# Cross-attention block on eight cores: both modalities' value weights split into high and low parts, two normalisations on ScalarE, and a new order of calls

## The diff under test

1. `SPLIT_VO` holds both modalities, so that the first one's value product is three fp32r passes as well. ScalarE makes four more `hi_vo`, GpSimd four more `lo_vo`.
2. The second half of `x` and both contexts are normalised by ScalarE (scale and bias of an activation) and no longer by VectorE. The bias is the mean's negative (VectorE, `minus_x`, `minus_ctx`) times the reciprocal deviation (GpSimd, `shift_x`, `shift_ctx`).
3. The calls of all four engines stand in a new order. The lists are shown in part; what follows on VectorE and GpSimd, and at the end of the other two, is moved by a few places in the same manner.

```diff
-        SPLIT_VO = [(1, e) for e in range(EC)]
+        SPLIT_VO = [(m, e) for m in (0, 1) for e in range(EC)]
...
             key_term(0)
+            turn_z2(0)
             joined_weights(1, 2)
-            turn_z2(0)
             turn_z2(1)
             joined_weights(1, 3)
             scores(0)
             scores(1)
+            project(2)
             row_terms()
-            project(2)
             turn_z2(2)
+            turn_z2(3)
             key_term(1)
-            turn_z2(3)
             row_term_columns()
             project(3)
             output_weights(0)
             scores(2)
-            turn_probs(0)
             scores(3)
             output_weights(1)
+            turn_probs(0)
+            output_weights(2)
+            context(0)
             turn_probs(1)
-            output_weights(2)
+            turn_probs(2)
             output_weights(3)
-            turn_probs(2)
-            context(0)
             context(2)
+            context(1)
             turn_probs(3)
-            context(1)
+            output(0)
+            constant_row(0)
             context(3)
-            constant_row(0)
-            output(0)
+            constant_row(1)
             output(1)
-            constant_row(1)
             output(2)
             turn_y(0)
+            turn_y(1)
             output(3)
-            turn_y(1)
             turn_y(2)
             linear(0)
...
             def hi_vo(m, e):
                 act.wait_ge(vo_loaded[m][e // 2], 16)
                 act.wait_ge(M_full, 2 * DC)
+                act.wait_ge(bias_products, 2 * EC)
                 if m:
                     act.wait_ge(u_sums, 6)
                 copy(vo_hi[m][:, e, :], vo[m][:, e, :]).then_inc(vo_hi_done[m][e], 1)
+
+            def norm_x(b):
+                act.wait_ge(x_nb_done, 1)
+                for i, n in enumerate(range(b * T, (b + 1) * T)):
+                    copy(z1[:, n, :], x_in[:, n, :], scale=x_rstd[:, n:n + 1], bias=x_nb[:, i:i + 1]).then_inc(z1_ready, 1)
+
+            def norm_ctx(m):
+                act.wait_ge(ctx_nb_done, m + 1)
+                for n in range(TILES):
+                    copy(z2[:, m, n, :], z2[:, m, n, :], scale=ctx_rstd[:, m, n:n + 1],
+                         bias=ctx_nb[:, m, n:n + 1]).then_inc(z2_ready, 1)
 
...
             bias_product(0, 0)
+            hi_z1(0, 0)
             bias_product(0, 1)
+            hi_z1(0, 1)
             bias_product(0, 2)
-            hi_z1(0, 0)
-            hi_z1(0, 1)
             hi_z1(0, 2)
             hi_z1(0, 3)
             hi_M(0, 0)
...
             hi_M(0, 2)
             hi_M(0, 3)
             query_product(0, 0)
+            bias_product(0, 3)
             query_product(0, 1)
-            bias_product(0, 3)
             query_product(0, 2)
             query_product(0, 3)
+            norm_x(1)
             hi_z1(1, 0)
             hi_z1(1, 1)
             hi_z1(1, 2)
             hi_z1(1, 3)
+            norm_ctx(0)
             bias_product(1, 0)
             bias_product(1, 1)
+            bias_product(1, 2)
+            bias_product(1, 3)
+            evict_z2(0)
             evict_t(0)
             evict_t(1)
-            bias_product(1, 2)
-            evict_z2(0)
             evict_z2(1)
             hi_M(1, 0)
+            hi_vo(0, 3)
             hi_M(1, 1)
-            bias_product(1, 3)
-            query_product(1, 0)
             hi_M(1, 2)
             hi_M(1, 3)
+            query_product(1, 0)
             query_product(1, 1)
             query_product(1, 2)
             query_product(1, 3)
+            hi_vo(0, 2)
+            norm_ctx(1)
+            hi_vo(0, 1)
+            hi_vo(0, 0)
             row_terms()
+            evict_z2(2)
+            hi_vo(1, 2)
             hi_vo(1, 0)
-            hi_vo(1, 1)
-            evict_z2(2)
-            exp(0)
-            hi_vo(1, 2)
             hi_fc(0)
             evict_z2(3)
             hi_vo(1, 3)
-            normalise(0)
-            evict_probs(0)
+            hi_vo(1, 1)
             hi_fc(1)
             hi_WA(0)
+            exp(0)
+            normalise(0)
             exp(1)
+            hi_WA(1)
+            evict_probs(0)
+            hi_fc(2)
+            exp(2)
             normalise(1)
-            exp(2)
-            hi_WA(1)
+            normalise(2)
+            hi_WA(2)
+            hi_c(0)
             exp(3)
-            hi_WA(2)
-            normalise(2)
-            hi_fc(2)
             evict_probs(1)
+            evict_probs(2)
             hi_fc(3)
-            evict_probs(2)
             hi_WA(3)
             normalise(3)
+            hi_c(1)
             hi_row(0)
+            hi_c(2)
+            evict_probs(3)
             hi_row(1)
...
+            def minus_x(b):
+                dve.wait_ge(x_stats, (b + 1) * T)
+                nc.vector.tensor_scalar(x_nm[:], x_mv[:, b * T:(b + 1) * T, 0], -1.0, None, ALU.mult).then_inc(x_nm_done, 1)
+
+            def minus_ctx(m):
+                dve.wait_ge(ctx_stats, (m + 1) * TILES)
+                nc.vector.tensor_scalar(ctx_nm[:, m], ctx_mv[:, m, :, 0], -1.0, None, ALU.mult).then_inc(ctx_nm_done, 1)
 
...
             x_moments(1)
+            minus_x(1)
             ctx_moments(0)
-            norm_x(1)
+            minus_ctx(0)
             lo_z1(1, 0)
             lo_z1(1, 1)
             lo_z1(1, 2)
             lo_z1(1, 3)
+            key_term(0)
             ctx_moments(1)
-            key_term(0)
-            norm_ctx(0)
             output_row(0, 0)
+            minus_ctx(1)
             output_row(0, 1)
             output_row(0, 2)
+            lo_M(1, 0)
             output_row(0, 3)
-            lo_M(1, 0)
             lo_M(1, 1)
             lo_M(1, 2)
             lo_M(1, 3)
             output_row(1, 0)
+            output_row(1, 1)
+            linear_row(0)
             row_max(0)
-            norm_ctx(1)
+            row_terms()
             row_max(1)
             key_term(1)
-            output_row(1, 1)
             evict_t(2)
-            row_terms()
+            linear_row(1)
+            evict_t(3)
             output_row(1, 2)
             exp_biases(0)
+            output_row(1, 3)
+            lo_WA(0)
...
+            def shift_x(b):
+                pool.wait_ge(x_nm_done, 1)
+                pool.wait_ge(x_rstd_done, b + 1)
+                nc.gpsimd.tensor_tensor(x_nb[:], x_nm[:], x_rstd[:, b * T:(b + 1) * T], ALU.mult).then_inc(x_nb_done, 1)
+
+            def shift_ctx(m):
+                pool.wait_ge(ctx_nm_done, m + 1)
+                pool.wait_ge(ctx_rstd_done, m + 1)
+                nc.gpsimd.tensor_tensor(ctx_nb[:, m], ctx_nm[:, m], ctx_rstd[:, m], ALU.mult).then_inc(ctx_nb_done, 1)
+
...
             rstd_x(0)
             rstd_x(1)
+            shift_x(1)
             sum_bias_products(0)
             rstd_ctx(0)
+            shift_ctx(0)
             sum_products(0)
+            sum_bias_products(1)
             rstd_ctx(1)
-            sum_bias_products(1)
+            shift_ctx(1)
+            lo_vo(0, 3)
             sum_products(1)
+            lo_vo(0, 2)
+            lo_vo(0, 0)
+            lo_vo(0, 1)
             lo_vo(1, 0)
             lo_vo(1, 2)
             lo_vo(1, 1)
...
```

More of the change, by code:

```diff
@@ L117, in build @@
         ctx_ve, ctx_rstd = sb("ctx_ve", [P, 2, TILES]), sb("ctx_rstd", [P, 2, TILES])
+        x_nm, x_nb = sb("x_nm", [P, T]), sb("x_nb", [P, T])
+        ctx_nm, ctx_nb = sb("ctx_nm", [P, 2, TILES]), sb("ctx_nb", [P, 2, TILES])
         y_bn, y_mv = sb("y_bn", [P, TILES, 6]), sb("y_mv", [P, TILES, 2])
@@ L187, in build @@
         z1_ready = sem("z1_ready")
+        x_nm_done, x_nb_done, ctx_nm_done, ctx_nb_done = sem("x_nm_done"), sem("x_nb_done"), sem("ctx_nm_done"), sem("ctx_nb_done")
         ctx_bn_done, ctx_stats = sem("ctx_bn_done"), sem("ctx_stats")
@@ L694, in _ @@
             hi_vo(1, 3)
-            normalise(0)
-            evict_probs(0)
+            hi_vo(1, 1)
             hi_fc(1)
             hi_WA(0)
+            exp(0)
+            normalise(0)
             exp(1)
+            hi_WA(1)
+            evict_probs(0)
+            hi_fc(2)
+            exp(2)
             normalise(1)
-            exp(2)
-            hi_WA(1)
+            normalise(2)
+            hi_WA(2)
+            hi_c(0)
             exp(3)
-            hi_WA(2)
-            normalise(2)
-            hi_fc(2)
             evict_probs(1)
+            evict_probs(2)
             hi_fc(3)
-            evict_probs(2)
             hi_WA(3)
             normalise(3)
+            hi_c(1)
             hi_row(0)
+            hi_c(2)
+            evict_probs(3)
             hi_row(1)
[L714 to L717, removed]
             constant_row(0)
             hi_c(3)
+            constant_row(1)
             centre_y(0)
-            constant_row(1)
+            centre_y(1)
             hi_y(0)
-            centre_y(1)
             centre_y(2)
             hi_y(1)
+            hi_y(2)
             centre_y(3)
-            hi_y(2)
             hi_y(3)
```

(49 more changed lines are left out.)

## The program it belongs to

```python
def _cma(x1, x2, ln1_g, ln1_b, ln2_g, ln2_b, Wq, bq, Wk, bk, Wv, bv, Wo, bo):
    x1n = _ln(x1, ln1_g, ln1_b)
    x2n = _ln(x2, ln2_g, ln2_b)
    q = x1n @ Wq + bq
    k = x2n @ Wk + bk
    v = x2n @ Wv + bv
    attn = softmax(einsum('bqe,bke->bqk', q, k) * E ** -0.5)
    return einsum('bqk,bke->bqe', attn, v) @ Wo + bo
...
output = out_a + out_v + text
residual = output
return _ln(output, ln_g, ln_b) @ fc_W + fc_b + residual
```

## Where the time went without the edit

| from the page | value |
|---|---|
| profiled execution: time, span of the slowest core | 98.58 us, 96.8 us |
| span of the eight cores | 95.9 to 96.8 us |
| TensorE matmuls (PE): busy, share of the span | 91.5 us, 95% |
| weight loads (PEld) | 74.8 us, 77% |
| VectorE (DVE) | 56.6 us, 58% |
| ScalarE (ACT) | 45.2 us, 47% |
| GpSimd (POOL) | 37.7 us, 39% |
| chain that ended last, by engine | PE 84%, DMA 7%, DVE 4% |

### Profiler output for the unedited kernel

One profiled execution on the slowest core, in us unless ns is written; L12 is line 12 of the kernel. 1 busy time (PEld: TensorE's weight loads), 2 busy tenths in 40 slices (PEclk: granted clock), 3 DMA queues, 4 the chain that ended last, 5 costly groups with the idle time before them and its releaser, 6 DMA issues.

```text
span 96.8 us, 1392 instructions; the slowest of 8 cores (95.9 to 96.8 us)
## 1 busy us (share of the span) xinstructions
PE 91.5 (95%) x460; PEld 74.8 (77%) x460; DVE 56.6 (58%) x128; ACT 45.2 (47%) x96; POOL 37.7 (39%) x48
## 2 busy tenths in 40 slices
PE   5996999998999999999999999999999999999980
PEld 5994688987989857885588647888888788888870
DVE  1006468974789799396005985993619647831930
ACT  5112339405368916509839948949512244152000
POOL 6001200399530475703980000007290499982000
PEclk9999999999999999999999999999999999999999
DMA  2989999999999700000000000000000000000272
GB/s 38 299 193 305 279 279 350 311 338 337 286 290 321 290 14 0 7 0 0 0 0 0 0 0 0 0 0 7 0 0 0 0 0 3 0 0 0 104 262 74
DMA packets 4477, 10.62 MB, mean 110 GB/s; under 512 B 499, under 2 KB 755, under 8 KB 4470
## 3 DMA queue, kind: packets, MB, share of 16 engines
q1 hardware_dynamic: 4326, 10.51, 34.9%
q10 hardware_dynamic: 144, 0.02, 0.1%
HBM read 9.48 MB, written 1.05 MB: 109 GB/s over the span
## 4 chain that ended last, share of the span: by engine, by line
PE 84%; DMA 7%; DVE 4%; POOL 1%; issue 1%; ACT 0%; SPq 0%; POOLq 0%
PE turn L287 39%; PE prod L287 38%; DMA x_in<-in_x_dram 7%; DVE x_bn L762 1%; PE turn L317 1%; DVE z L770 1%; PE turn L461 1%; PE prod L370 1%; PE prod L422 1%; PE turn L370 1%; PE prod L461 1%; PE turn L422 1%; POOL x_rstd L1018 1%; DVE z L891 0%; DVE z1T L734 0%
## 5 line engine op out<-in xcount | busy, mean ns | idle before, releaser
L287 PE MATMUL prod<-qk 128*128 128x258 f32 x64 | 15.2, 386 | 0.9 <-DMA qk<-in_qk_dram 0.9
L287 PEld LDWEIGHTS prod<-qk 128*128 128x128 f32 x64 | 11.9, 194 | 2.8 <-DMA qk<-in_qk_dram 1.3
L287 PE MATMUL turn<-z1T,M 128*128 128x256 f32 (+1 forms) x72 | 12.4, 325 | 0.4 <-DVE z1T L734 0.4
L287 PEld LDWEIGHTS turn<-z1T,M 128*128 128x128 f32 x72 | 10.4, 188 | 1.9 <-issue 0.7
L997 POOL TENSOR_TENSOR vo_lo<-vo,vo_hi 128x770 fp32r<-128x770 f32 x4 | 7.2, 1821 | 5.8 <-ACT vo_hi L545 5.8
L1000 POOL TENSOR_TENSOR u_prod<-u_prod 128x514 f32<-128x514 f32 x6 | 7.0, 1162 | 6.0 <-ACT u_prod L545 5.7
L545 ACT ACTIVATE u_prod<-qk 128x257 f32<-128x257 f32 x8 | 4.0, 510 | 7.8 <-DMA qk<-in_qk_dram 7.0
L997 POOL TENSOR_TENSOR row_parts<-c_row,row_parts 128x512 fp32r<-128x512 f32 x1 | 1.3, 1276 | 15.3 <-ACT row_parts L545 15.3
L287 PE MATMUL turn<-vo 128*128 128x512 f32 x16 | 7.2, 592 | 0.0
L734 DVE TENSOR_TENSOR z1T<-turn,z1T 128x256 fp32r<-128x256 f32 (+1 forms) x10 | 4.3, 472 | 4.3 <-ACT z1T L545 4.3
L1061 POOL TENSOR_TENSOR z<-z,f_row 128x512 f32<-128x512 f32 x4 | 5.2, 1303 | 3.9 <-ACT f_row L545 3.6
(11 more groups left out here) (129 smaller groups left out, 204.8 us busy)
## 6 DMA issues: line engine op xcount, KB each, us to landing
qk<-in_qk_dram SPq DMA_DIRECT2D x8, 385.0 KB, 10.5
vo<-in_vo_dram SPq DMA_DIRECT2D x4, 770.0 KB, 17.0
x_in<-in_x_dram SPq DMA_DIRECT2D x2, 512.0 KB, 8.6
fcW<-in_L_xattn_fc_W_dram SPq DMA_DIRECT2D x1, 1024.0 KB, 18.8
out_dram<-z SPq DMA_DIRECT2D x3, 256.0 KB, 3.0
z<-in_ctx_dram SPq DMA_DIRECT2D x1, 512.0 KB, 12.5
z<-in_fside_BxSxS_dram SPq DMA_DIRECT2D x1, 512.0 KB, 13.7
out_dram<-z SPq DMA_DIRECT2D x2, 128.0 KB, 1.9
```

The source lines that it names most:

```text
L287: return nc.tensor.matmul(out, l, r, start=start, stop=stop)
```

## Measured

Change in run time: +1.6%.

| | before | after |
|---|---|---|
| time, median | 98.65 us | 100.27 us (99.88 to 101.04) |
| ratio to before, 95% interval | 1 | 1.0162 (1.0133 to 1.0191) |
| profiled execution: time, span of the slowest core | 98.58, 96.8 us | 100.06, 98.2 us |
| median core: span over the runs, about | 96.4 us | 96.9 us |

What follows compares the result with a forecast made beforehand. The prediction took TensorE to bound the kernel: 98.6 us less 1.3 us for two value products in three passes gives 97.3, plus 0.2 us for small new waits makes 97.5 us, between 96.7 and 98.6.

Steps and rivals of the forecast that it cites:

- within 2%: Whole kernel: time within 2% of before, chance 0.89; faster by over 2% had 0.08, slower by over 2% had 0.03.
- The price of the passes on TensorE: Both value products: three passes take 2.78 us against 3.43 plain, 0.65 us less each, 1.3 us for two.
- TensorE alone sets the time: After the first stages to the final stores: TensorE never idles, so its own savings reach the end in full.
- the other engines keep up, with 0.2 us for new waits: Feeding of the new split: ScalarE and GpSimd deliver in time; 0.2 us allowed for small new waits.
- the first product's low parts: Before the first value product: GpSimd's subtractions make it ready by about 44.0, as TensorE arrives at about 44.4.
- the second modality's low parts ready near 51.3 us: Second modality's value product: GpSimd's four subtractions end near 51.3, before their last use near 53.
- The way to the other side: First value product: GpSimd's chain starts some 3 us later, TensorE waits for low parts, about 100 us; no separate chance.

## Looking back

### Why the forecast went wrong

The forecast was 97.5 us: TensorE never stands idle behind its early stage, three fp32r passes take 0.65 us less than a plain float32 value product, two products change, so 1.3 us less, and the feeding engines keep up to within 0.2 us. Measured were 100.27 us against 98.65, 1.6% slower. That this is still within 2%, which the forecast held most likely, is chance: the time moved the other way.

**The price of the passes on TensorE held.** The first value product took 2.80 us where nothing stopped it, with the sums moved to PSUM, against 3.43 us as plain float32; the third product with the context behind it fell from 5.16 to 4.52 us, at full clock. That is 0.63 and 0.64 us, 1.3 us in all, as forecast. That TensorE alone sets the time did not hold.

**The step that failed is the one that the other engines keep up, with 0.2 us for new waits.** It was worked out for ScalarE and for GpSimd, in their own durations, and GpSimd did have the first product's low parts ready near 43.9 us (forecast 44.0), as TensorE came to it at 43.8. VectorE was left out, on the tacit ground that its calls keep their durations. They do not while GpSimd subtracts. Two additions of four numbers per partition, 0.36 us together before, took 0.93 and 1.92 us, each ending about 0.1 us behind a GpSimd subtraction of 1.82 us. Behind them in VectorE's list stood the copy that frees the PSUM bank of the first value product, and TensorE stopped for 1.76 us, more than the whole gain.

The Trainium skill, "SBUF — State Buffer", section "Who interferes with whom", states that VectorE and GpSimd share one pair of SBUF ports, that a `tensor_scalar` in a two-port mode, or an instruction with two SBUF inputs, takes part in it, and that the later one blocks until the earlier instruction has ended. The trace agrees: the additions end about 0.1 us behind the ends of subtractions, and read from PSUM they take 0.35 us beside the same subtractions. That the additions ran in a two-port mode no run here shows.

**The main cause of the slowdown is this stall, and it was shown, not only argued.** With only the additions' input moved to PSUM, and one wait of TensorE adapted to it, they took 0.35 us beside the same subtractions, TensorE did not stop, and the time fell by 2.0 us to 98.27 us. With their call moved behind the copy instead, they still took 2.50 us and the time fell by 1.1 us only, to 99.19: the stall then held up the next copy and the next subtraction.

**About two thirds of the 2.0 us is TensorE's clock, which the forecast did not reckon with.** After the 1.76 us pause the granted clock fell from 1.00 to 0.50 on one to three of the eight cores in each execution, and the value product there took 4.44 us in place of 2.90; the slowest core is the time. With matmuls put into the pause, and the value product as late as ever, every core kept its full clock and the kernel took 99.00 us. So of the way from 98.27 to 100.27 us, 0.73 us is the net cost of the pause and 1.27 us the clock. It is a net cost because the pause hid another loss: with it gone, the second value product took 4.01 us in place of 2.98, and this 1.03 us with the 0.73 us accounts for about all of the 1.76 us.

**The rest of the gain was lost to the same neighbourhood.** With the stall gone the split was worth nothing clear of noise: 98.27 us with it, 98.33 without it and its feeding. The forecast had the second modality's low parts ready near 51.3 us; they came at 53.4, since an output row on VectorE took 1.67 us in place of 0.75 beside GpSimd, and GpSimd had to wait for that row. With the two rows moved to an earlier idle time of VectorE the kernel took 97.60 us, 1.1% faster than before; 0.64 us is saved there in the third product, while the first one still gains next to nothing: it takes 3.41 us, as TensorE waits for a low part in it.

**The way to the other side that the forecast named gave about the right time, 100 us, for the wrong reason.** It had GpSimd's low parts late at the first value product. They were there; the bank was not free. Late low parts stopped TensorE only once the stall had been taken away or moved.

Left open: why the pause brought the clock down on some cores and not on others, and what the normalisations on ScalarE and the new order were worth by themselves. The kernel with the split undone and the sums in PSUM stood at 0.9973 of the time before (0.9941 to 1.0005), which does not tell it from 1.

### What to carry to other kernels

When work is added to GpSimd, list what VectorE runs in the same stretch and mark the calls that read SBUF alone. Here additions of four numbers, and updates with two inputs in SBUF, were held up behind the GpSimd instruction beside them, for up to 1.92 and 2.42 us; other kinds were not tried. A copy that frees a PSUM bank for TensorE should not stand behind such a call. Where a small intermediate can lie in PSUM, put it there. A pause of TensorE must be priced with the clock behind it: here a wait of 1.76 us cost a core up to 1.54 us more, and in every execution at least one of the eight cores had that fall.

### What the runs showed of the hardware that was not expected

- An addition of four numbers per partition took up to 1.92 us beside a GpSimd subtraction; two of them took 0.35 us beside the same subtractions when their input lay in PSUM.
- Calls of VectorE with two inputs in SBUF were stretched in the same way: updates of 512 numbers that took 0.75 us alone took 1.67 and 2.42 us.
- The same pause of 1.7 to 2.0 us brought the granted clock to 0.50 on one core and left it at 1.00 on seven, in one execution; on core 2 it stood at 0.50 through 48 to 50 us, and was back at 1.00 in the next stretch. Waits of 1.0 to 2.2 us for the first weights, near 9 us, were followed by no such fall in any profiled execution.
